# The passage from block 0 to block 1 of a macaron network: early norms and keys, one value stage, signals per key group, the second norm row by row

### Which function is being tuned?

```python
x = x + 0.5 * ffn(layernorm(x), ...)      # block 0: six layers of local attention and FFN
x = x + attn(layernorm(x), Wqkv, Wproj)   # the causal stage: one head, full prefix
x = x + 0.5 * ffn(layernorm(x), ...)      # block 1: the same six layers, same weights

def attn(x, Wqkv, Wproj):
    q, k, v = jnp.split(x @ Wqkv, 3, axis=-1)
    w = jnp.einsum('btc,bsc->bts', q, k) * C ** (-0.5)
    a = jax.nn.softmax(jnp.where(causal, -jnp.inf, w), axis=-1)
    return jnp.einsum('bts,bsc->btc', a, v) @ Wproj

def ffn(x, ...):                          # x is (1, 2048, 128), 16 heads of 64, window 32
    for i in range(6):
        x = attn_layer(shift_tokens(x), Wqkv[i], ...) + x   # windowed attention, rotary
        x = ffn_layer(shift_tokens(x), ...) + x             # layernorm, gated GELU
    return x
```

### What was edited?

The half step and the first norm are cut into five parts (tiles 0-3, 4-7, 8-11, 12-14, 15), and half steps, means, centrings, squares and variances of the first three parts are placed in the last steps of block 0, behind work of its last tile; their roots are one power on GpSimd. Tiles 12 to 15 keep the ten root steps of VectorE, now on four columns. `Wv Wproj` is multiplied once, early in block 0, so that values need one stage; the weights of the causal stage are loaded at the start. The key, value and query jobs are put in another order, over more banks. Scores, transposes and exponentials signal per group of four key tiles. The second norm runs a row at a time, inside the next causal row, and row 15's inside block 1's first step, whose tile 12 is rounded during the causal stage, as are four of the weight chunks of its second layer.

```diff
+            def full_step(s, at):
+                if s == 4:
+                    values_and_out(pe)
                 run(at[5], scores, 0)
...
                 run(at[7], variance)
+                if final(at[7]):
+                    seam_means(pe, 2)
                 run(at[3], project_qk, 0)
...
                 run(at[6], transpose_p, 0)
+                if final(at[6]):
+                    seam_means(pe, 0)
                 run(at[7], spread)
+                if final(at[7]):
+                    seam_variance(pe, 1)
                 run(at[5], scores, 1)
...
                 run(at[6], p_times_v)
+                if final(at[6]):
+                    seam_means(pe, 1)
                 run(at[5], project_v, 0)
                 run(at[7], ffn_up)
+                if final(at[7]):
+                    seam_variance(pe, 2)
                 run(at[4], transpose_q, 0)
...
                 run(at[6], mean)
-
-            def layer_step(at):
+                if final(at[6]):
+                    seam_variance(pe, 0)
+
...
                 run(at[1][0], project_qk, 1)
+                if s == 1:
+                    row_out(pe, TILES - 1)
                 run(at[2][3], scores, 0)
                 run(at[2][3], transpose_k, 1)
                 run(at[2][1], variance)
...
+                if s == 1:
+                    row_means(pe, TILES - 1)
...
                 run(at[1][0], project_qk, 2)
+                if s == 1:
+                    row_variance(pe, TILES - 1)
+                    row_spreads(pe, TILES - 1)
...
                 run(at[5], over_deviation)
+                if final(at[5]):
+                    seam_centre(dve, 2)
+                    seam_half(dve, 3)
...
+                for p in range(3):
+                    if final(at[p]):
+                        seam_half(dve, p)
+                if final(at[4]):
+                    seam_centre(dve, 0)
                 run(at[5], hidden)
+                if final(at[5]):
+                    seam_variance_eps(dve)
                 run(at[1], sine, 2)
                 run(at[3], sum_of_exp, 1)
+                if final(at[4]):
+                    seam_centre(dve, 1)
                 run(at[4], add_attention)
...
                 run(at[1][2], less_max, 1)
-                run(at[0][0], round_x)
+                if s == 0:
+                    row_add(dve, TILES - 1)
+                else:
+                    run(at[0][0], round_x)
                 run(at[1][2], sum_of_exp, 0)
                 run(at[1][1], add_attention)
                 run(at[1][2], inverse_sum, 0)
                 run(at[1][2], sum_of_exp, 1)
-                weights(s - 0, 0)
+                if s > 0:
+                    weights(s, 0)
                 run(at[1][1], less_mean)
-                weights(s - 0, 1)
...
+        SEAM = [(0, 4), (4, 8), (8, 12), (12, 15), (15, 16)]
+        SEAM_X = [(0, 4), (4, 8), (8, 12), (12, 16)]
+        SEAM_LATE = 12
+        SEAM_MEAN_BANKS, SEAM_VARIANCE_BANK, SEAM_SPREAD_BANKS = (4, 2, 4, 7, 5), 6, (2, 4, 0, 5)
+
+        def of_tiles(buf, a, b):
+            return buf[:, a * P:b * P]
+
+        def seam_means(pe, p):
+            a, b = SEAM[p]
+            pe.wait_ge(h_x, p + 2)
+            bank = take_bank(pe, SEAM_MEAN_BANKS[p], (seam_xc, p + 2))
+            nc.tensor.matmul(bank[:, 0:(b - a) * P], mean_w[:, :], of_tiles(xm, a, b), start=True, stop=True)\
+                .then_inc(seam_mean, 1)
+
+        def seam_squares(p):
+            a, b = SEAM[p]
+            return raw[:, min(p, 3), :] if p < 3 else raw[:, 3, (a - 12) * P:(b - 12) * P]
+
+        def seam_variance(pe, p):
+            a, b = SEAM[p]
+            if a == 0:
+                take_bank(pe, SEAM_VARIANCE_BANK, (seam_eps, 2))
+            elif a == SEAM_LATE:
+                take_bank(pe, SEAM_VARIANCE_BANK, (seam_step, 2))
+            pe.wait_ge(seam_sq, p + 2)
+            for t in range(a, b):
+                last = nc.tensor.matmul(banks[SEAM_VARIANCE_BANK][:, t:t + 1],
+                                        seam_squares(p)[:, (t - a) * P:(t - a + 1) * P], mean_w[:, 0:1],
+                                        start=True, stop=True, skip_group_check=True)
+            last.then_inc(seam_var, 1)
+
+        def seam_spreads(pe, j):
+            a, b = SEAM_X[j]
+            if a < SEAM_LATE:
+                pe.wait_ge(seam_root, 2)
+            else:
+                pe.wait_ge(seam_step, ROOT_STEPS + 1)
+            bank = take_bank(pe, SEAM_SPREAD_BANKS[j], (seam_x, j + 2))
+            for t in range(a, b):
+                last = nc.tensor.transpose(bank[:, (t - a) * P:(t - a + 1) * P],
+                                           rstd[:, t:t + 1].broadcast_to([P, P]), identf[:, :])
+            last.then_inc(seam_spread, 1)
+
+        def seam_square(act, p):
+            if p == 0:
+                for i in range(4):
+                    act.wait_ge(rope_done[i], LAST_N[0] + 2)
+            act.wait_ge(seam_xc, p + 2)
+            nc.scalar.activation(seam_squares(p), of_tiles(xT, *SEAM[p]), ACT.Square).then_inc(seam_sq, 1)
+
+        def seam_half(dve, p):
+            a, b = SEAM[p]
+            dve.wait_ge(x_done, LAST_N[0] - TILES + b + 2)
+            half_step(dve, a, b)
+
+        def seam_centre(dve, p):
+            a, b = SEAM[p]
+            dve.wait_ge(seam_mean, p + 2)
+            nc.vector.tensor_tensor(of_tiles(xT, a, b), of_tiles(xm, a, b),
+                                    banks[SEAM_MEAN_BANKS[p]][:, 0:(b - a) * P], ALU.subtract).then_inc(seam_xc, 1)
+
+        def seam_variance_eps(dve):
+            dve.wait_ge(seam_var, 3 + 1)
+            nc.vector.tensor_scalar(norm_var[:, 0:SEAM_LATE], banks[SEAM_VARIANCE_BANK][:, 0:SEAM_LATE], EPS, None,
+                                    ALU.add).then_inc(seam_eps, 1)
+
+        def seam_roots(pool):
+            pool.wait_ge(seam_eps, 2)
+            hold(pool)
+            nc.gpsimd.tensor_tensor(rstd[:, 0:SEAM_LATE], norm_var[:, 0:SEAM_LATE], minus_half[:, 0:SEAM_LATE],
+                                    ALU.pow).then_inc(seam_root, 1)
+
+        def seam_late_roots(dve):
+            dve.wait_ge(seam_var, len(SEAM) + 1)
+            for k in range(ROOT_STEPS):
+                root_step(dve, seam_step, k, banks[SEAM_VARIANCE_BANK][:, SEAM_LATE:TILES], EPS, ALU.add,
+                          rstd[:, SEAM_LATE:TILES], tuple(norm_t[:, i, :] for i in range(3))).then_inc(seam_step, 1)
+
+        def seam_scale(dve, j):
+            a, b = SEAM_X[j]
+            dve.wait_ge(seam_spread, j + 2)
+            nc.vector.tensor_tensor(of_tiles(xT, a, b), of_tiles(xT, a, b),
+                                    banks[SEAM_SPREAD_BANKS[j]][:, 0:(b - a) * P], ALU.mult).then_inc(seam_x, 1)
...
+        def values_and_out(pe):
+            pe.wait_ge(ld_causal, 3 * 16)
+            bank = take_bank(pe, BANKS[0][0].down, (wvp_placed, 2))
+            nc.tensor.matmul(bank[:, 0:P], awvt, awproj, start=True, stop=True).then_inc(wvp_done, 1)
+
+        def place_values_and_out(act):
+            act.wait_ge(wvp_done, 2)
+            nc.scalar.activation(wvp[:, :], banks[BANKS[0][0].down][:, 0:P], ACT.Copy).then_inc(wvp_placed, 1)
...
+        p2 = [[chunk(xm, 0), chunk(xm, 1), chunk(xm, 2), chunk(xT, 0)],
+              [chunk(xA, 1), chunk(xA, 2), chunk(xT, 1), chunk(xT, 2)]]
...
-        sbank = banks[4:8]
-        tbank = banks[2:4]
+        SCORE_BANKS, TURN_BANKS, SUM_BANK, ROW_BANK = (0, 5, 6, 7), (2, 4), 1, 3
+        sbank, tbank = [banks[b] for b in SCORE_BANKS], [banks[b] for b in TURN_BANKS]
+        ROW_OUT, ROW_MEAN, ROW_VAR, ROW_SPREAD = slice(0, P), slice(P, 2 * P), slice(2 * P, 2 * P + 1), slice(3 * P, 4 * P)
         A_SCALE = float(P) ** -0.5
-        JOBS = [(1, j) for j in range(CHUNKS)] + [(0, j) for j in QC] + [(2, j) for j in range(CHUNKS)]
-        FOR_SCORES = CHUNKS + len(QC)
-        NQ = len(JOBS)
+        K_, V_, Q_ = range(3)
+        JOBS = [(K_, 0, 2), (V_, 0, 4), (K_, 1, 1), (K_, 2, 3), (V_, 1, 2), (K_, 3, 4), (Q_, 3, 1), (V_, 2, 2), (V_, 3, 3)]
+        FOR_SCORES = 1 + JOBS.index((Q_, 3, 1))
...
+        def row_out(pe, i):
+            r = i - FIRST_Q
+            bank = take_bank(pe, ROW_BANK, (row_x, r + 2))
+            pe.wait_ge(c_on, r + 2)
+            nc.tensor.transpose(bank[:, ROW_OUT], on2[:, :], identf[:, :]).then_inc(c_ot, 1)
+
+        def row_means(pe, i):
+            pe.wait_ge(c_x, i - FIRST_Q + 2)
+            nc.tensor.matmul(banks[ROW_BANK][:, ROW_MEAN], mean_w[:, :], tile_of(xm, i), start=True, stop=True,
+                             skip_group_check=True).then_inc(row_mean, 1)
+
+        def row_variance(pe, i):
+            pe.wait_ge(row_sq, i - FIRST_Q + 2)
+            nc.tensor.matmul(banks[ROW_BANK][:, ROW_VAR], fxsq[:, :], mean_w[:, 0:1], start=True, stop=True,
+                             skip_group_check=True).then_inc(row_var, 1)
+
+        def row_spreads(pe, i):
+            pe.wait_ge(row_root, i - FIRST_Q + 2)
```

(181 more changed lines are left out.)

378 lines of the change are left out of this document (176 added, 202 removed).

### What does the profiler show before the change?

How to read it: one execution, slowest core, us unless ns; L and a number is a source line. 1 busy time by engine, 2 the same in 40 slices (tenths; PEclk the granted TensorE clock), 3 DMA queues, 4 the chain that set the end, 5 groups by cost and what they waited for, 6 DMA issues and landing times. The chain is left out here.

```text
span 2115.7 us, 88189 instructions; the slowest of 8 cores (2096.8 to 2115.7 us)
## 1 busy us (share of the span) xinstructions
PE 1989.8 (94%) x32725; PEld 1695.9 (80%) x32725; DVE 1778.3 (84%) x4311; ACT 1670.7 (79%) x3209; POOL 1723.6 (81%) x2187
## 2 busy tenths in 40 slices
PE   4999999999999999999999999999988689897887
PEld 3788888888888888888888888888864468776776
DVE  6899899999999999999999999999942579777873
ACT  1798898998988988989989989889853368775774
POOL 3999888998989988999889988899820379877873
PEclk7999999999999999999999999999987899999998
DMA  5111212112121122112121121211210011221110
GB/s 161 38 42 48 72 40 69 41 43 80 38 62 50 43 75 58 47 46 74 43 68 41 43 79 40 67 44 42 73 47 0 0 52 36 64 84 57 47 48 26
DMA packets 68921, 112.51 MB, mean 53 GB/s; under 512 B 9898, under 2 KB 39218, under 8 KB 66835
## 3 DMA queue, kind: packets, MB, share of 16 engines
q1 hardware_dynamic: 68500, 106.86, 17.2%
HBM read 46.93 MB, written 0.13 MB: 22 GB/s over the span
## 5 line engine op out<-in xcount | busy, mean ns | idle before, releaser
L1146 POOL TENSOR_TENSOR qk<-raw,scratch 128x512 f32<-128x512 f32 x468 | 599.1, 1281 | 57.3 <-PE bank L336 39.9
L1185 POOL TENSOR_TENSOR qk<-qk,inv 128x512 f32<-128x512 f32 x468 | 479.3, 1048 | 0.2 <-POOL inv L1173 0.2
L596 ACT ACTIVATE scratch<-bank 128x512 f32<-128x512 f32 x468 | 267.8, 595 | 173.7 <-PE bank L326 157.5
L324 PE MATMUL bank<-w_hi,x_hi 128*128 128x512 f32 x702 | 335.6, 478 | 25.8 <-POOL x_lo L1138 11.2
L869 DVE TENSOR_TENSOR scratch<-bank,tab 128x256 f32<-128x256 f32 x936 | 345.6, 411 | 2.8 <-POOL tab L1132 0.5
L878 DVE TENSOR_REDUCE sums<-scratch 128x8 f32<-128x512 f32 x468 | 316.5, 678 | 15.0 <-ACT scratch L596 11.4
L859 DVE TENSOR_TENSOR raw<-bank,tab 128x512 f32<-128x512 f32 x468 | 317.8, 681 | 2.3 <-issue 2.2
L1191 POOL TENSOR_TENSOR scratch<-scratch,rinv 128x512 f32<-128x512 f32 x234 | 243.0, 1042 | 76.0 <-DVE rinv L901 47.3
L585 ACT ACT_TABLE_LOAD x230 | 295.1, 1283 | 6.5 <-issue 2.3
L336 PE MATMUL bank<-identf,qk 128*128 128x128 f32 x1872 | 285.2, 277 | 9.6 <-POOL qk L1185 5.1
L654 ACT ACTIVATE pT<-bank 64x512 f32<-64x512 f32 x468 | 276.4, 591 | 8.3 <-PE bank L336 2.6
(11 more groups left out here) (121 smaller groups left out, 3675.3 us busy)
## 6 DMA issues: line engine op xcount, KB each, us to landing
v_area<-v_area SPq DMA_DIRECT2D x234, 192.0 KB, 3.3
wraw<-w_qkv_dram SPq DMA_DIRECT2D x12, 1536.0 KB, 8.6
v_area<-v_area SPq DMA_DIRECT2D x105, 128.0 KB, 2.3
trig_sb<-trig_dram SPq DMA_DIRECT2D x96, 128.0 KB, 3.3
wo<-w_o_dram SPq DMA_DIRECT2D x12, 512.0 KB, 4.8
w<-w_dram SPq DMA_DIRECT2D x12, 341.0 KB
w<-w_dram SPq DMA_DIRECT2D x12, 128.0 KB
xm<-x_t_dram SPq DMA_DIRECT2D x1, 1024.0 KB, 6.1
```

Source lines behind the costliest of these rows:

```text
L324: nc.tensor.matmul(out[:, :], hi, w_part(w_hi, a.L, k), start=True, stop=False)
L1146: nc.gpsimd.tensor_tensor(qk[:, i, :], cosp[:, i, :], sinp[:, i, :], ALU.add).then_inc(rope_done[i], 1)
L1185: nc.gpsimd.tensor_tensor(heads(qk[:, i, :]), heads(qk[:, i, :]), per_head(rnorm[:, i, :]), ALU.mult).then_inc(norm_done[i], 1)
```

### How long did it take before?

| | us |
|---|---|
| time, median of 3 runs (2113.35 to 2116.33) | 2113.77 |
| profiled execution, its time | 2117.52 |
| profiled execution, span of its slowest core | 2115.7 |
| TensorE busy | 1989.8 (94%) |
| VectorE busy | 1778.3 (84%) |
| ScalarE busy | 1670.7 (79%) |
| GpSimd busy | 1723.6 (81%) |

### What happened to the run time?

Faster: a run takes 1.7% less time than it did.

| | before | after |
|---|---|---|
| time, median | 2115.05 us (2113.35 to 2117.75, 4 runs) | 2080.43 us (2079.21 to 2082.64, 4 runs) |
| ratio after / before | | 0.9834, 95% interval 0.9822 to 0.9846 |
| spans of the eight cores in the profiled execution | 2096.8 to 2115.7 us | 2069.0 to 2078.9 us |

The account below looks back on a forecast made before the run. The prediction took the passage between the blocks as a chain whose every step the end waits for. About 40 us gained there, less 1 to 3 and about 2 given back, made net about 36: 2078 us, between 2068 and 2090.

Parts of the forecast that it names:

- The first causal scores come 16 us earlier: From block 0's last x to row 12's scores: only tiles 12 to 15 still need the norm, so scores start 16 us earlier.
- the 12 us left over: After block 0's last x: norm of tiles 12 to 15, two key jobs and the query job, about 12 us by old pieces.
- Group signals and one value stage close the gap behind row 12 (9.6 us), and row 13 loses its waits and slow matmuls (4 to 5 us): Causal rows: row 13's scores follow row 12's after about 7 us, not 16.8; row 13 itself gains 4 to 5 us.
- a small term of row 13: In row 13: waits and slow-clock matmuls of 2.08 us (1.10 in the next rows) go, 4 to 5 us together.
- Rows 14 and 15 gain nothing, norm pieces cost 0.5 us each: Causal rows 14 and 15: bound by TensorE at 11 us, no gain; the norm pieces add 0.5 us each.
- Tile 12 is ready when the last sum ends, 11 us: After row 15's weighted sum: tile 12 projects at once for block 1, saving 11 us.
- Norm work in VectorE's full steps costs 1 to 3 us: Last steps of block 0: half steps and centrings in VectorE's full steps give back 1 to 3 us.
- Row 15's norm holds up block 1's first rotations by 2 us: Start of block 1: row 15's norm delays the first rotations, giving back about 2 us.
- Net 36 us: Whole kernel: about 40 us gained between the blocks, less what is given back, net about 36 us, 2078 us.
- The other side, a slow clock through the new stretch, 2123 us: Rival: rows at twice their TensorE time, block 0's last steps stall; gives back some 45 us, 2123 us; slower: 0.03.

### Why was the prediction nearly right?

The kernel before took 2115 us, the changed one 2080 (ratio 0.9834, interval 0.9822 to 0.9846). **The main cause is that the passage between the blocks (from the last x of block 0 to the first projection of block 1), a chain in which each engine waited for the next, shrank from 98.4 to 59.3 us, mean of eight cores; with its four parts (first norm early, signals per key group, one value stage, second norm inside the rows) undone together it took 92.5 us, and the ratio was back at 1.0009 (0.9963 to 1.0055).** The largest part is the early first norm: with it alone put back behind the last x the kernel took 2096.8 us. Point by point:

- *The first causal scores come 16 us earlier.* Measured 28.7 to 12.8 us after the last x, 15.9. The size was right: the 12 us left over were added up from their pieces, and the old way was read off the trace with its slow clock in it. The reason was incomplete: it named only work moved out of the chain. With the first norm alone put back that way took 31.3 us, and with TensorE's waits then filled by useless matmuls 25.6 us on the two cores whose granted clock stayed at 1.00. So about 5.6 us of these 18.5 were clock. The old passage has the same sign: TensorE waited, fell to its slow level (0.50, 1.2 of 2.4 GHz) and took 2.05 us for a pair of matmuls that takes 1.02; no run priced the clock in that kernel itself. Against these 18.5 us stand 2.6 (31.3 less 28.7) that the rest of the change loses on that way, and no run says by what. The prediction saw the clock only as a danger to the new stretch and as a small term of row 13. It went the other way.
- *Group signals and one value stage close the gap behind row 12 (9.6 us), and row 13 loses its waits and slow matmuls (4 to 5 us).* Measured from the end of one row's scores to the end of the next: 19.1 to 6.8 us, and 0.6 us in the row behind it, 12.9 together against about 14. The two parts cover each other: with signals for whole rows alone it was 13.1 us, with two value stages alone 12.0, with both (and both norms put back) 12.0. About 2.6 us were the slow clock of half the cores (16.5 us on the four at full clock, mean of all 19.1). And 4.5 us (16.5 to 12.0) belong to neither part: in the old kernel a table load of ScalarE, 1.28 us, and its last value copies also stood ahead of row 13's scores. The prediction counted them under the two parts.
- *Rows 14 and 15 gain nothing, norm pieces cost 0.5 us each.* Row 14 won 0.6 (counted above), row 15 0.1; the last stretch, with row 14's norm in it, lost 1.5 us. With the second norm taken out of the rows, rows 14 and 15 and the last stretch were 1.8 us shorter together. Right in kind, a little more than the 1.0 us forecast.
- *Tile 12 is ready when the last sum ends, 11 us.* Measured 11.4 to -0.3, 11.7. With the norm done after the last row the gap was 10.2 us and the kernel took 2088.4 us.
- *Norm work in VectorE's full steps costs 1 to 3 us.* This term was too small: the tail of block 0 (from the last tile's entry into the last layer to its last x) grew from 73.3 to 76.9 us, and fell to 73.9 when the norm was moved out. Two steps paid 0.7 to 0.9 us each for their half steps, as reckoned. What was overlooked is TensorE's queue, where a mean of the norm stood ahead of a spread that was ready 0.9 us sooner, and the step of tile 14 grew from 10.7 to 12.0 us; and the clock, which fell on two cores in the last step (8.1 and 8.8 us in place of 5.7).
- *Row 15's norm holds up block 1's first rotations by 2 us.* The hold-up came, but this term was too large: the first rotation started 5.2 us after the first projection, against 4.5 with the norm done before block 1 and 4.9 in the kernel before, both behind projections at the slow clock, and its input had been ready for 1.4 us. So it is 0.7 to 1.4 us. From the first projection to the end the kernels took 437.2, 436.9 and 437.6 us, and the cores of one execution lie up to 10 us apart in it, so in that time it can't be seen.
- *Net 36 us.* Measured 34.6 in the times and 34.0 in the profiled spans, mean of eight cores: 39.1 us in the passage against 40 forecast, less 3.6 in the tail and 1.9 ahead of it, which no term held and no run explains, plus 0.4 behind the passage. A hold-up that came smaller and a tail that came larger cancelled in part, so the closeness of the net is partly luck.
- *The other side, a slow clock through the new stretch, 2123 us.* It did not come as such: from 1595 to 1640 us the granted clock was 1.00 on all eight cores. It was near, though. One core of the changed kernel was at 0.50 from 1573 to 1585 us and at 0.80 in the next 10, and needed 14.0 us to the first scores where the others needed 12.3 to 12.9. With signals for whole rows TensorE waited 4.10 us ahead of row 13, and all eight cores fell to between 0.50 and 0.84.

On this mechanism the Trainium skill, TensorE: Matmul & The Clock Gate, section "What's actually happening", says that "the default state is throttled, and activity releases the throttle", with 1.2 and 2.4 GHz as its two levels. The runs here agree in part: 0.50 behind waits with 2.05 us a pair, 1.00 with 1.02 us where real work stood; but the useless matmuls brought 1.00 on two cores only, and on the six others the clock fell in spite of them. The same page of the Trainium skill, section "Why this matters for your kernels", advises against idle gaps between bursts of matmuls; by that advice the early norm should be worth more than the work it moves, and it was, 18.5 us against 12.9.

### What carries over to other kernels?

A stretch in which engines wait for each other in turn cost twice here: the waits, and the slow TensorE clock behind them (after a wait of 4.10 us a pair of score matmuls took 2.08 us in place of 1.12). So price such a stretch at both clock levels before you sum durations. Two parts that close the same gap must be priced together: undone singly they brought row 13 back from 6.8 to 13.1 and 12.0 us, and undone together to 12.0. What the undone parts do not bring back, here 5.9 us of the passage, is a third cause to look for in the old trace, such as a table load. When work is slipped into a full pipeline, look at the order of every queue it enters, not at the busiest engine alone: one mean placed ahead of a spread that was ready held it up by 0.9 us, more than the 0.68 us of VectorE work that the mean was meant to prepare.

### What did the hardware show that was not expected?

- Matmuls whose results nobody reads can shorten a kernel: with the first norm put back behind the last x, 38 of them gave 2091.5 us against 2096.8 without them (ratios 0.9886 and 0.9908 to the kernel before, intervals 0.9868 to 0.9904 and 0.9888 to 0.9928, so the gain of the whole kernel is likely, not certain; that of the stretch is plain, 25.6 us against 31.2 on cores that kept the clock).
- That program kept the clock at 1.00 on two cores and let it fall to 0.50 to 0.62 on five others and 0.82 on one, from 1585 to 1595 us. In the kernel before, four cores ran row 13 at full clock (16.5 us) and four did not (21.1 to 22.4 us). One core's trace is therefore not enough to price a stretch that lies near the edge.
- GpSimd's power took 2.28 us for 12 columns, 1.01 for 4 and 0.55 for one, so it grows with the columns, while VectorE's ten root steps took about 2.0 us for four columns and about 2.1 for sixteen.
